# A bidirectional GRU inside a one-core kernel: directions on the two partition halves, scans for pairs of gate operations, input products for 15 steps at once

## The diff under test

The forward direction now lies on partitions 0 to 63 and the reverse direction on 64 to 127, with 16 columns for both; each gate's weight tile is 128x128 with the two directions' 64x64 blocks on its diagonal. A gate pair `(r*hn + xn)` and `((1-z)*n + z*h)` is computed by one multiply-add scan over interleaved columns: the first element of each pair is multiplied by 0 and so starts anew, the second one does the sum. The second scan writes the state where TensorE reads it. The input products are computed for 15 steps (240 columns) at a time, into a second set of banks, one of the four parts after the 2nd, 5th, 8th and 11th step of a chunk. The biases of r, z and of n's input side are given to the activations; the bias of n's recurrent side comes in by a product with ones. The copies that build the moving operand and the two memsets of the zeros follow the new layout, as does the turn of the states.

```diff
+LEN = 15
...
-                steps = sb("steps", [128, T, 2 * B])
+                steps = sb("steps", [128, T, B])
                 both = {**col, **fields(first, EARLY)}
                 token_mixer(nc, x, (pack, early), (cst, first), both, core, steps, resall, ps)
-                states = sb("states", [64, T, 2 * B])
+                states = sb("states", [128, T + 1, 2 * B])
...
-            nc.vector.memset(steps[0:64, :, B:], 0.0)
-            nc.vector.memset(steps[64:128, :, 0:B], 0.0)
...
+        bias = sb("gate_bias", [128, 2])
+        r = sb("zero_r", [128, 2, 2 * B])
+        npre = sb("n_before_tanh", [128, 2, 2 * B])
+        z = sb("z", [128, 2, B])
+        keep = sb("zero_one_minus_z", [128, 2, 2 * B])
+        mixed = sb("n_zh", [128, 2, 2 * B])
+        s_set = sem("g_places_zeroed")
...
+        wih = [col["wih"][:, g * 128:(g + 1) * 128] for g in range(3)]
+        whh = [col["whh"][:, g * 128:(g + 1) * 128] for g in range(3)]
...
-            step(0, 0, True)
-            with eng.Fori(0, rounds) as i:
-                for j in range(UNROLL):
-                    step(i * UNROLL + (j + 1), (j + 1) % 2, False)
-
+            with eng.Fori(0, chunks // 2) as i:
+                for q in range(2):
+                    for j in range(LEN):
+                        step(i * (2 * LEN) + (q * LEN + j), q, j, True)
+            for j in range(LEN):
+                step((chunks - 1) * LEN + j, 0, j, False)
+
+        def rz(gate, q, j):
+            return ps[:, 2 * gate + q, j * B:(j + 1) * B]
+
+        def pair(q, j):
+            return ps[:, 4 + q, j * 2 * B:(j + 1) * 2 * B]
 
         @block.tensor
         def _(pe):
-            def step(s, k, first):
-                xs = steps[:, bass.ds(s, 1), :].rearrange("p o b -> p (o b)")
-                bank = [ps[0:64, 4 * k + q, 0:N] for q in range(4)]
-
-                def add_bias(q):
-                    return nc.tensor.matmul(bank[(0, 1, 3, 2)[q]], bias[:, q, :], which[:], start=True,
-                                            stop=(first and q == 3))
-
-                def add_input(q, gate, stop):
-                    return nc.tensor.matmul(bank[q], wih[gate], xs, start=False, stop=stop)
-
-                add_bias(2)
-                add_input(3, 2, True)
-                add_bias(0)
-                mr = add_input(0, 0, first)
-                mn = add_bias(3)
-                add_bias(1)
-                mz = add_input(1, 1, first)
-                if first:
-
-                    mr.then_inc(s_r, 1)
-                    mn.then_inc(s_n, 1)
-                    mz.then_inc(s_z, 1)
-                    return
-
-                pe.wait_ge(s_h, s * 2)
-                nc.tensor.matmul(bank[0], whh[0], hmov[:, 1 - k, :], start=False, stop=True).then_inc(s_r, 1)
-                nc.tensor.matmul(bank[2], whh[2], hmov[:, 1 - k, :], start=False, stop=True).then_inc(s_n, 1)
-                nc.tensor.matmul(bank[1], whh[1], hmov[:, 1 - k, :], start=False, stop=True).then_inc(s_z, 1)
-            pe.wait_ge(s_b, BIAS_LINKS)
+            def inputs(s, q, part):
+                xs = steps[:, bass.ds(s, LEN), :].rearrange("p s b -> p (s b)")
+                if part < 2:
+                    nc.tensor.matmul(ps[:, 2 * part + q, 0:LEN * B], wih[part], xs,
+                                     start=True, stop=True, skip_group_check=True)
+                elif part == 2:
+                    nc.tensor.matmul(ps[:, 4 + q, 1:2 * LEN * B:2], wih[2], xs,
+                                     start=True, stop=True, skip_group_check=True)
+                else:
+                    nc.tensor.matmul(ps[:, 4 + q, 0:2 * LEN * B:2], col["bhn"], col["ones"],
+                                     start=False, stop=True, skip_group_check=True)
+
+            def step(s, q, j, more):
+                h = states[:, bass.ds(s, 1), 1::2].rearrange("p o b -> p (o b)")
+                pe.wait_ge(s_h, s + 1)
+                nc.tensor.matmul(rz(0, q, j), whh[0], h, start=False, stop=True, skip_group_check=True).then_inc(s_r, 1)
+                nc.tensor.matmul(pair(q, j)[:, 0::2], whh[2], h, start=False, stop=True, skip_group_check=True).then_inc(s_n, 1)
+                nc.tensor.matmul(rz(1, q, j), whh[1], h, start=False, stop=True, skip_group_check=True).then_inc(s_z, 1)
+                if more and j % 3 == 1 and j < 12:
+                    inputs(s + (LEN - j), 1 - q, j // 3)
+
+            for part in range(4):
+                inputs(0, 0, part)
             run(pe, step)
 
         @block.scalar
         def _(act):
-            def step(s, k, first):
+            def step(s, q, j, more):
+                k = (q * LEN + j) % 2
                 act.wait_ge(s_r, s + 1)
-                nc.scalar.activation(r[:, k, :], ps[0:64, 4 * k, 0:N], ACT.Sigmoid).then_inc(s_rs, 1)
+                nc.scalar.activation(r[:, k, 1::2], rz(0, q, j), ACT.Sigmoid, bias=bias[:, 0:1]).then_inc(s_rs, 1)
                 act.wait_ge(s_z, s + 1)
-                nc.scalar.activation(z[:, k, :], ps[0:64, 4 * k + 1, 0:N], ACT.Sigmoid).then_inc(s_zs, 1)
+                nc.scalar.activation(z[:, k, :], rz(1, q, j), ACT.Sigmoid, bias=bias[:, 1:2]).then_inc(s_zs, 1)
                 act.wait_ge(s_pre, s + 1)
-                nc.scalar.activation(n[:, k, :], npre[:, k, :], ACT.Tanh).then_inc(s_ns, 1)
+                nc.scalar.activation(mixed[:, k, 0::2], npre[:, k, 1::2], ACT.Tanh, bias=col["bih"][:, 2:3]).then_inc(s_ns, 1)
+            act.wait_ge(s_set, 1)
             run(act, step)
 
         @block.vector
         def _(dve):
...
-
-            def step(s, k, first):
+            nc.vector.memset(r[:], 0.0)
+            nc.vector.memset(keep[:], 0.0)
+            nc.vector.tensor_tensor(bias[:], col["bih"][:, 0:2], col["bhh"][:, 0:2], ALU.add).then_inc(s_set, 1)
+            nc.vector.memset(states[:, 0, :], 0.0).then_inc(s_h, 1)
+            dve.wait_ge(s_set, 1)
+
+            def step(s, q, j, more):
+                k = (q * LEN + j) % 2
                 dve.wait_ge(s_rs, s + 1)
                 dve.wait_ge(s_n, s + 1)
-                nc.vector.tensor_tensor(rn[:, k, :], ps[0:64, 4 * k + 2, 0:N], r[:, k, :], ALU.mult).then_inc(s_rn, 1)
-                dve.wait_ge(s_rn, s + 1)
-                nc.vector.tensor_tensor(npre[:, k, :], rn[:, k, :], ps[0:64, 4 * k + 3, 0:N], ALU.add).then_inc(s_pre, 1)
-
+                nc.vector.tensor_tensor_scan(npre[:, k, :], r[:, k, :], pair(q, j), 0.0, ALU.mult, ALU.add).then_inc(s_pre, 1)
                 dve.wait_ge(s_zs, s + 1)
-                nc.vector.tensor_scalar(omz[:, k, :], z[:, k, :], -1.0, 1.0, ALU.mult, ALU.add).then_inc(s_omz, 1)
-                if first:
-                    nc.vector.memset(zh[:, k, :], 0.0).then_inc(s_zh, 1)
-                else:
-                    dve.wait_ge(s_st, s)
-                    nc.vector.tensor_tensor(zh[:, k, :], z[:, k, :], states[:, bass.ds(s - 1, 1), :].rearrange("p o b -> p (o b)"),
-                                            ALU.mult).then_inc(s_zh, 1)
+                nc.vector.tensor_scalar(keep[:, k, 1::2], z[:, k, :], -1.0, 1.0, ALU.mult, ALU.add).then_inc(s_omz, 1)
+                dve.wait_ge(s_h, s + 1)
+                nc.vector.tensor_tensor(mixed[:, k, 1::2], z[:, k, :], states[:, bass.ds(s, 1), 1::2].rearrange("p o b -> p (o b)"),
+                                        ALU.mult).then_inc(s_zh, 1)
                 dve.wait_ge(s_omz, s + 1)
+                dve.wait_ge(s_zh, s + 1)
                 dve.wait_ge(s_ns, s + 1)
-                nc.vector.tensor_tensor(m[:, k, :], omz[:, k, :], n[:, k, :], ALU.mult).then_inc(s_m, 1)
-                dve.wait_ge(s_zh, s + 1)
-                dve.wait_ge(s_m, s + 1)
-                nc.vector.tensor_tensor(hmov[0:64, k, 0:B], m[:, k, 0:B], zh[:, k, 0:B], ALU.add).then_inc(s_h, 1)
-                nc.vector.tensor_tensor(hmov[64:128, k, B:], m[:, k, B:], zh[:, k, B:], ALU.add).then_inc(s_h, 1)
-                nc.vector.tensor_tensor(states[:, bass.ds(s, 1), :].rearrange("p o b -> p (o b)"), m[:, k, :], zh[:, k, :],
-                                        ALU.add).then_inc(s_st, 1)
+                nc.vector.tensor_tensor_scan(states[:, bass.ds(s + 1, 1), :].rearrange("p o b -> p (o b)"), keep[:, k, :],
+                                             mixed[:, k, :], 0.0, ALU.mult, ALU.add).then_inc(s_h, 1)
             run(dve, step)
...
-            nc.scalar.copy(hist[0:64], states[:, :, 0:B]).then_inc(s_cp, 1)
+            nc.scalar.copy(hist[0:64], states[0:64, 1:T + 1, 1::2]).then_inc(s_cp, 1)
...
+        gates = [(w[f"attn_fwd_w_{side}"][64 * g:64 * g + 64].T, w[f"attn_rev_w_{side}"][64 * g:64 * g + 64].T) for g in range(3)]
+        f["w" + side] = np.concatenate([two(*g) for g in gates], axis=1)
+        f["b" + side] = np.concatenate([w[f"attn_fwd_b_{side}"].reshape(3, 64), w[f"attn_rev_b_{side}"].reshape(3, 64)], axis=1).T
+    f["bhn"] = low(f["bhh"][:, 2][None])
+    f["ones"] = np.ones((128, LEN * B), np.float32)
```

(51 more changed lines are left out.)

## What the kernel has to compute

```python
def gru_scan(x, w_ih, w_hh, b_ih, b_hh):
    xp = jnp.einsum('bsd,hd->bsh', x, w_ih) + b_ih
    xp = jnp.swapaxes(xp, 0, 1)
    h0 = jnp.zeros((x.shape[0], H), x.dtype)
    def step(h, xt):
        gh = h @ w_hh.T + b_hh
        r = jax.nn.sigmoid(xt[:, :H] + gh[:, :H])
        z = jax.nn.sigmoid(xt[:, H:2 * H] + gh[:, H:2 * H])
        n = jnp.tanh(xt[:, 2 * H:] + r * gh[:, 2 * H:])
        h_new = (1.0 - z) * n + z * h
        return (h_new, h_new)
    _, ys = jax.lax.scan(step, h0, xp)
    return jnp.swapaxes(ys, 0, 1)
...
fwd_out = gru_scan(xn, fwd_w_ih, fwd_w_hh, fwd_b_ih, fwd_b_hh)
rev_out = gru_scan(xn[:, ::-1], rev_w_ih, rev_w_hh, rev_b_ih, rev_b_hh)[:, ::-1]
```

## The kernel as it stood

| | before |
|---|---|
| time, median of 3 runs | 6443.17 us (6437.19 to 6459.97) |
| the profiled execution: its own time | 6439.88 us |
| the profiled execution: span of the core | 6437.9 us |
| TensorE busy (page, part 1) | 5882.6 us, 91% |
| VectorE busy | 4224.6 us, 66% |
| ScalarE busy | 2174.1 us, 34% |
| GpSimd busy | 3150.0 us, 49% |
| first and last start of the GRU's last operation of a step (L474) | 247.1 and 1076.2 us |

### Profiler output for the unedited kernel

The page is one execution under the profiler, slowest core; times in us unless marked ns, Lnnn a source line. Parts: engine busy times, 40 slices in busy tenths (PEclk is TensorE's granted clock), DMA queues, the critical chain, the costliest instruction groups (busy, mean ns, idle before and its releaser), DMA issues.

```text
span 6437.9 us, 103416 instructions
## 1 busy us (share of the span) xinstructions
PE 5882.6 (91%) x28770; PEld 3883.8 (60%) x28770; DVE 4224.6 (66%) x17211; ACT 2174.1 (34%) x5836; POOL 3150.0 (49%) x3045
## 2 busy tenths in 40 slices
PE   4577778359999999999999999999999999999999
PEld 2477775136666666666666666666666666666666
DVE  6655555778685758675757576767677676767621
ACT  2322222123333333333333333333333333333333
POOL 0000001167665656574756575756565656565650
PEclk7555556679999989998989999999999999999997
DMA  1000001223333323332323233333233323232330
GB/s 36 0 0 0 0 0 31 55 62 89 82 83 84 79 80 80 83 84 76 84 77 82 78 83 80 85 84 84 78 83 84 86 78 85 76 90 78 88 86 13
DMA packets 176724, 429.13 MB, mean 67 GB/s; under 512 B 72864, under 2 KB 76960, under 8 KB 175584
## 3 DMA queue, kind: packets, MB, share of 16 engines
q1 hardware_dynamic: 79312, 223.50, 12.7%
q0 software_dynamic: 96912, 199.72, 12.4%
HBM read 415.54 MB, written 9.06 MB: 66 GB/s over the span
## 4 chain that ended last, share of the span: by engine, by line
PE 77%; DVE 3%; issue 1%; ACT 0%; DMA 0%; ACTq 0%; DVEq 0%; POOLq 0%
PE ps L930 77%; DVE topi L1253 0%; DVE eq L1376 0%; DVE eq L1380 0%; DVE top L1247 0%; DMA half<-halves_dram 0%; DVE hot L1406 0%; DVE hot L1411 0%; DVE idxf L1415 0%; DVE eq L1384 0%; DVE sc L1259 0%; ACT ex L1150 0%; DVE eq L1388 0%; DVE cs L1259 0%; DVE fin L1247 0%
## 5 line engine op out<-in xcount | busy, mean ns | idle before, releaser
L922 POOL DMA_INDIRECT rows<-table_dram,idxT x3024 | 3114.4, 1030 | 1985.0 <-PE ps L930 1065.6
L1439 DVE SCALAR_TENSOR_TENSOR w<-ps,ex 128x750 f32<-128x750 f32 x1024 | 958.8, 936 | 1527.3 <-PE ps L930 1475.8
L930 PE MATMUL ps<-w,dtab 128*128 128x375 f32 x4096 | 1671.9, 535 | 0.0
L930 PE MATMUL ps<-u_dense,ktab 68*128 68x375 f32 x3840 | 1469.6, 506 | 0.0
L1150 ACT ACTIVATE ex<-ps 128x750 f32<-128x750 f32 x1024 | 814.7, 796 | 1241.3 <-PE ps L930 1202.4
L930 PEld LDWEIGHTS ps<-w,dtab 128*128 128x128 f32 x4096 | 865.5, 211 | 604.6 <-issue 160.9
L930 PEld LDWEIGHTS ps<-u_dense,ktab 68*128 68x128 f32 x3840 | 668.2, 193 | 321.0 <-issue 84.6
L930 PEld LDWEIGHTS ps<-wmat,rows 128*128 128x128 f32 x6048 | 750.5, 195 | 107.2 <-issue 79.1
L930 PE MATMUL ps<-wmat,rows 128*128 128x8 f32 x6048 | 748.6, 255 | 0.3 <-DVE wmat L1431 0.3
L930 PE MATMUL ps<-rank_dense,half 128*128 128x375 bf16 x1920 | 498.0, 343 | 2.6 <-DVE w L1439 2.6
L546 POOL TENSOR_TENSOR sums<-keymat 64x4096 f32<-64x4096 f32 x4 | 28.1, 7044 | 846.5 <-POOLq L481 846.5
(11 more groups left out here) (194 smaller groups left out, 7409.3 us busy)
## 6 DMA issues: line engine op xcount, KB each, us to landing
dtab<-dense_dram SPq DMA_DIRECT2D x256, 512.0 KB
ktab<-key_sums SPq DMA_DIRECT2D x256, 272.0 KB
rows<-table_dram,idxT POOLq DMA_INDIRECT x3024, 2.5
key_sums<-sums SPq DMA_DIRECT2D x4, 1024.0 KB, 6.7
xin<-x_dram SPq DMA_DIRECT2D x16, 187.5 KB
rows_in<-hh SPq DMA_DIRECT2D x16, 93.8 KB, 2.2
rows_in<-uu SPq DMA_DIRECT2D x16, 93.8 KB, 2.2
u_front<-rows_in SPq DMA_DIRECT2D x16, 93.8 KB, 2.4
```

Of the source, the lines that this page charges most:

```text
L922: nc.gpsimd.indirect_dma_start(out=rows[:, t, :], out_offset=None, in_=table[:, :], in_offset=bass.IndirectOffsetOnAxis(ap=idxT[:, c, t:t ...
L930: return nc.tensor.matmul(out_, lhsT, rhs, start=start, stop=stop)
L1439: nc.vector.scalar_tensor_tensor(w[:, p % 2, :, :], ps[:, 2:4, 0:T], float(K), ex[:, p % 2, :, :], ALU.is_gt, ALU.mult).then_inc(s_w, 1)
```

## Timing with the edit

New time over old: 1.0249, so slower.

The changed kernel took 6579.5 us (median of 10 runs), the kernel before 6418.75 us (median of 10 runs): 1.0249 times as long, 95% interval 1.0214 to 1.0284. It is slower by about 160 us.

The account below looks back on a forecast made before the run. Bound by latency, each GRU step waiting for the previous state: 1.55 to the scan + 0.15 weight columns + 0.24 scan = 1.94 us, 0.28 less than 2.22, so 105 us over 375 steps; 6338 us predicted, between 6285 and 6400.

Parts of the forecast that it names:

- 0.18 + 0.11 + 0.24: End of a GRU step: z*h, then a wait of 0.11 us, then a 32-column scan allowed 0.24 us.
- the stage is bound by latency: GRU: each of 375 steps waits for the state of the step before; 2.22 us a step, 833 us in all.
- z's sigmoid and z*h are the path: Counted from the state: z's sigmoid starts at 0.95 us, z*h ends at 1.44, the last scan begins at 1.55.
- the scan costs little: Scan of 32 columns ending a step: 0.24 us allowed, somewhat above m's 0.18, an estimate.
- the gain that was forecast: GRU step: 1.94 us, 0.28 us less; over 375 steps 105 us.
- The term that was mis-sized: Weight tiles with twice the columns: 0.15 us allowed until z's product is done, an estimate.
- a term of the sum put at nothing: State addresses from the loop's register: the prediction mentions no cost for them.
- the input products were counted as nothing: 240-column input products, about 1.03 us each, begin about 0.9 us into a step, end about at the next state.
- The way to a slower kernel that the prediction named: 100 input products delay the next r product 1.03 us, scans 0.1 us longer: 103 + 38 us back, 6479 us; slower 0.04.
- the wait before the last scan: Between z*h and the last scan: a wait of 0.11 us, as between m and the write.

## Afterwards

### Why the prediction was wrong

The prediction said 6338 us (6285 to 6400), faster; the kernel became slower, 1.025 times as long. The main cause: the weight tiles of the three recurrent products have 128 columns instead of 64, and at the granted clock of this stage (0.50, 1.2 GHz) the loading of these weights sets the distance between the products: 0.42 us where it was 0.22. From the first load to z's sigmoid it took 1.50 us instead of 0.89. With the changed kernel's recurrent products cut to 64 columns (which leaves out those of the reverse direction), a step fell from 2.66 to 2.02 us and the kernel became faster than before (0.985 times as long); with 128 columns put into the kernel before, its step grew from 2.22 to 2.79 us and it became 1.034 times as long.

Where each step's 0.45 us came from, by the timelines of the two kernels (in us):

| part of the path | before | after | by the prediction |
|---|---|---|---|
| state complete to first weight load | 0.06 | 0.14 to 0.15 | as before |
| first load to z's sigmoid | 0.89 | 1.50 | 0.89 + 0.15 |
| z's sigmoid | 0.19 | 0.28 | as before |
| its end to the start of z*h | 0.12 | 0.14 to 0.16 | as before |
| start of z*h to state complete | 0.96 | 0.60 | 0.18 + 0.11 + 0.24 |
| step | 2.22 | 2.67 | 1.94 |

- Right: the stage is bound by latency, z's sigmoid and z*h are the path once the first scan has shortened the way to the tanh, and the scan costs little (0.22 us on 32 columns; 0.24 was allowed). The end of the step did shrink, by 0.36 us (0.43 by the prediction). With all three added costs taken away at once (64 weight columns, the state at fixed addresses, no bias operand, which leaves out part of the work) an undisturbed step took 1.69 us, 0.53 less than before. So the gain that was forecast is there; it was spent elsewhere.
- The term that was mis-sized, and that turned the sign: 0.15 us were allowed for weight tiles of twice the columns; it is 0.61 us, or 229 us over 375 steps. The prediction gives no working for the allowance. With this term alone put right its step would be 2.40 us, already more than the 2.22 of before. Four kernels tell the weight columns from the moving columns, which the change halved: from the second load to the third it was 0.22 us with 64 weight columns and 32 moving ones, 0.21 with 64 and 16, 0.42 with 128 and 16, 0.43 with 128 and 32. The moving columns don't matter at this size, and the time goes with the weight columns. More weight columns also mean more partitions written by the product, and no run changes one without the other. The loads are named because in the trace they follow one another without a gap: a product's pair of loads takes 0.55 us, and the next pair begins 0.42 us after its start. That the new tile is half zeros saves nothing: the 128 columns put into the kernel before were filled with other weights and stood as far apart. The Trainium skill states the direction, in "TensorE: Matmul & The Clock Gate", section "LDWEIGHTS (loading the stationary operand)": the time goes with the columns and not with the contraction rows. The trace agrees on the columns (0.22 against 0.42 us); no run here changes the contraction rows. The size there, columns / 1.2 ns, is 107 ns for 128 columns, while here a product has two loads in fp32 in its 0.42 us, about 0.21 us for each, and the measurement decides.
- Overlooked, a term of the sum put at nothing: the state is read and written at an address from the loop's register. Now that TensorE, z*h and the scan all do so on the path, this costs 0.23 us a step. The trace shows the extra instructions (one line's queue entries, in ns and us), once for each of the 360 steps in the loop, on TensorE's queue for r's load and on VectorE's for the scan (z*h has them too):

```profile
L384 PEldq FUSED_REGOPS  x360: 55/55/60, 242.1 to 1202.4; - x180
...
L428 DVEq FUSED_REGOPS  x360: 57/57/65, 247.1 to 1204.7; - x180
```

  The last 15 steps, which have constant addresses, took 2.43 us, and with the state held at fixed addresses and a copy to the history behind the scan every step did: the kernel took 6452 us beside 6387 of the one before (1.012 times as long, where the changed kernel had 1.025). In the kernel before, TensorE read a small tile at fixed places; the history was written through the register behind the state that TensorE waits for, and z*h, which read it through the register, ended before the tanh.
- Overlooked as well: the bias operand makes an activation longer by about 0.09 us. Without it (the biases left out) z's sigmoid took 0.18 instead of 0.28 us and a step 0.09 us less. The Trainium skill says the same in "ScalarE: Activation LUTs", section "What ACT_TABLE_LOAD costs" (about 93 ns for each pointer operand), and the trace agrees.
- Right, but with luck: the input products were counted as nothing, as each would end about when the next state comes, and in a step of 2.67 us nothing waits for them. In a step of 1.7 us, shorter than the 1.94 forecast, the next load was held up by 0.15 us in 4 of 15 steps. The way to a slower kernel that the prediction named, these products standing in the way of the next one, is thus not what made it slower. What they removed from every step had been off the path, so it bought nothing.

The sum of the prediction with the measured terms: 1.94 + (0.61 - 0.15) + 0.23 + 0.09 - 0.02 (scan) = 2.70 us; measured 2.66. Of the rest, 0.02 us is the wait before the last scan, 0.09 us where the addresses are constant, for which the prediction had 0.11. What stays open is where the stages behind the GRU differ from one execution to another.

### What to carry to other kernels

In a chain of small products that wait for one another, count the weight columns: packing two independent 64-column problems into one block-diagonal 128-column tile doubled the distance between the products here (0.21 to 0.42 us), whether 16 or 32 columns moved. Before crediting a saving, ask whether the engine that is relieved was on the path, and what each operand on the path now costs: an address from a register and a bias pointer are small, but here they were paid in each of 375 steps. Keep what the next step waits for in a small tile with constant addresses, and copy it to the history behind the path.

### What the runs showed of the hardware

A multiply-add scan over 32 columns of 128 partitions takes 0.22 us, against 0.18 us for a plain operation of 32 columns on 64 partitions in the kernel before, so it is cheap next to two operations with a wait between them. Three operations on the path that took their addresses from the loop's register cost 0.23 us a step together. Weight tiles of 64 and 128 columns in fp32 at the granted clock of 0.50 set distances of 0.21 and 0.43 us between products, whether 16 or 32 columns move.
